# First windowed attention: another order of TensorE's products, a second key part on GpSimd

### What does this kernel compute?

```python
samp = samp.reshape(B, C, NW, NS)
k = _conv1x1(samp, Wk, bk).reshape(B * HEADS, HC, NW, NS).transpose(0, 2, 1, 3)
v = _conv1x1(samp, Wv, bv).reshape(B * HEADS, HC, NW, NS).transpose(0, 2, 1, 3)
...
attn = jnp.einsum('bwqc,bwcs->bwqs', wq, k)
bias = posembed[:, _RI, _CI].reshape(HEADS, NW, WS * WS, NS)
attn = attn.reshape(B, HEADS, NW, WS * WS, NS) + bias[None]
attn = jax.nn.softmax(attn, axis=-1).reshape(B * HEADS, NW, WS * WS, NS)
out = jnp.einsum('bwqs,bwcs->bwqc', attn, v)
```

### What does the change do?

TensorE's step puts products of one tile shape together: two groups of logits at a time, weightings 0 to 2 in a row, and the other products between. The short part (the 16 positions left over) takes place 3 of the seven, so places 3 to 5 of before move to 4 to 6; the accumulation ends at the last place. VectorE's and ScalarE's lists follow this order. The second part of the keys is made by GpSimd, ahead of the third, and no longer by ScalarE.

```diff
+        PLACES = (0, 1, 2, WHOLE, 3, 4, 5)
...
-            wide += [("logits", n, 0)] + [("k", n + AHEAD)] * (n + AHEAD < NW) + [("logits", n, g) for g in range(1, PAIRS)]
+            wide += [("logits", n, 0), ("logits", n, 1)] + [("k", n + AHEAD)] * (n + AHEAD < NW) + [("logits", n, 2), ("logits", n, 3)]
...
-            width = PAIRS * C if i < WHOLE else C
+            width = PAIRS * C if PLACES[i] < WHOLE else C
...
+                def second_part(n):
+
+                    pool.wait_ge(wide_out, wide_use["k", n] + 1)
+                    if n >= 2:
+                        pool.wait_ge(k_in[(n - 2) % STACKS], len(TERMS) * DMA * ((n - 2) // STACKS + 1))
+                    pool.tensor_copy(kparts[:, n % 2, 1], krest[:, n % 2]).then_inc(k_second, 1)
+
                 def third_part(n):
+                    second_part(n)
                     pool.wait_ge(k_second, n + 1)
...
# turn and weigh: part = PLACES[i] in place of i
-                                             turned[:, k % TURNED, C * g:C * g + C], start=(i == 0), stop=False)
+                                             turned[:, k % TURNED, C * g:C * g + C], start=(i == 0), stop=(i == PARTS - 1))
                     else:
 
-                        last = pe.matmul(ups[:, n % END], v_beyond[:, n % 2], turned[:, k % TURNED, 0:C], start=False, stop=True)
+                        last = pe.matmul(ups[:, n % END], v_beyond[:, n % 2], turned[:, k % TURNED, 0:C], start=False, stop=False)
...
# TensorE's step
                     logits(n, 0)
+                    logits(n, 1)
                     if n:
                         turn(old, 0)
                         turn(old, 1)
...
                         turn(old, 2)
+                    project_v(n, 0)
+                    if n:
                         weigh(old, 0)
-                    logits(n, 1)
+                        weigh(old, 1)
+                        weigh(old, 2)
+                    logits(n, 2)
+                    logits(n, 3)
                     if n:
-                        weigh(old, 1)
                         turn(old, 3)
                         turn(old, 4)
-                    logits(n, 2)
-                    project_v(n, 0)
-                    if n:
-                        weigh(old, 2)
-                    logits(n, 3)
+                    project_v(n, 1)
                     if n:
                         weigh(old, 3)
                         turn(old, 5)
                         turn(old, 6)
-                    project_v(n, 1)
-                    if n:
                         weigh(old, 4)
                         weigh(old, 5)
                         weigh(old, 6)
...
# VectorE's step
+                    biased(n, 0)
                     if n:
                         copy(old, 0)
-                    biased(n, 0)
+                    biased(n, 1)
                     if n:
                         scale(old)
...
                         rest_of_keys(n + AHEAD)
-                    biased(n, 1)
                     biased(n, 2)
...
# ScalarE's step
+                    exps(n, 0)
                     if n:
                         copy(old, 1)
-                    if n + AHEAD < NW:
-                        first_part(n + AHEAD)
-                    exps(n, 0)
                     for group, stage in finishing(n):
                         if stage == 0:
                             copy_scales(group)
+                    if n + AHEAD < NW:
+                        first_part(n + AHEAD)
+                    exps(n, 1)
+                    copy_v(n, 0)
                     if n:
                         copy(old, 3)
-                    exps(n, 1)
-                    copy_v(n, 0)
                     exps(n, 2)
+                    copy_v(n, 1)
                     if n:
                         copy(old, 5)
                     exps(n, 3)
-                    copy_v(n, 1)
-                    if n + AHEAD < NW:
-                        second_part(n + AHEAD)
```

More of the change, by code:

```diff
@@ L837, in turn @@
                         wait_turned(pe, *earlier(n, i, 2))
-                    if i < WHOLE:
+                    part = PLACES[i]
+                    if part < WHOLE:
                         for g in range(PAIRS):
-                            last = pe.transpose(tps[k % 2][:, C * g:C * g + C], prob[:, n % 2, g, C * i:C * i + C], ident[:])
+                            last = pe.transpose(tps[k % 2][:, C * g:C * g + C], prob[:, n % 2, g, C * part:C * part + C], ident[:])
                     else:
@@ L853, in weigh @@
                     wait_turned(pe, n, i)
-                    if i < WHOLE:
+                    part = PLACES[i]
+                    if part < WHOLE:
                         for g in range(PAIRS):
-                            last = pe.matmul(ups[32 * g:32 * g + 32, n % END], v[:, n % 2, i, 32 * g:32 * g + 32],
-                                             turned[:, k % TURNED, C * g:C * g + C], start=(i == 0), stop=False)
+                            last = pe.matmul(ups[32 * g:32 * g + 32, n % END], v[:, n % 2, part, 32 * g:32 * g + 32],
+                                             turned[:, k % TURNED, C * g:C * g + C], start=(i == 0), stop=(i == PARTS - 1))
                     else:
-                        last = pe.matmul(ups[:, n % END], v_beyond[:, n % 2], turned[:, k % TURNED, 0:C], start=False, stop=True)
+                        last = pe.matmul(ups[:, n % END], v_beyond[:, n % 2], turned[:, k % TURNED, 0:C], start=False, stop=False)
                     last.then_inc(weigh_mm, 1)
@@ L1035, in first_part @@
                                    ACT.Copy).then_inc(k_first, 1)
-                def second_part(n):
-                    act.wait_ge(wide_out, wide_use["k", n] + 1)
-                    act.activation(kparts[:, n % 2, 1], krest[:, n % 2], ACT.Copy).then_inc(k_second, 1)
                 def copy(n, i):
@@ L1100, in _ @@
                     first_part(n)
-                    second_part(n)
                 for n in range(NW):
```

### What did one profiled run look like?

One profiled execution on the slowest core, in us unless ns is written; L12 is line 12 of the kernel. 1 busy time (PEld: TensorE's weight loads), 2 busy tenths in 40 slices (PEclk: granted clock), 3 DMA queues, 4 the chain that ended last, 5 costly groups with the idle time before them and its releaser, 6 DMA issues. The chain is left out here.

```text
span 1474.0 us, 26520 instructions; the slowest of 8 cores (1467.3 to 1474.0 us)
## 1 busy us (share of the span) xinstructions
PE 1338.0 (91%) x10152; PEld 695.2 (47%) x10152; DVE 1043.9 (71%) x1912; ACT 931.9 (63%) x1444; POOL 215.6 (15%) x194
## 2 busy tenths in 40 slices
PE   3599639999999999999977599999999999989999
PEld 2455316666666666666645213333333333323444
DVE  5699746666766666766736597898898888833664
ACT  2499727777777777777734105666667666686552
POOL 4744322112112112112133000000000000000000
PEclk9799969999999999999989658999999999998999
DMA  9568597666766666665408850000000000000000
GB/s 234 222 196 237 174 207 170 155 161 146 172 142 160 157 156 151 154 159 143 114 10 191 202 134 1 6 1 6 2 5 7 1 18 17 1 6 28 6 6 12
DMA packets 136135, 150.12 MB, mean 102 GB/s; under 512 B 61920, under 2 KB 131496, under 8 KB 134600
## 3 DMA queue, kind: packets, MB, share of 16 engines
q1 hardware_dynamic: 135144, 147.64, 40.2%
q10 hardware_dynamic: 864, 0.77, 0.2%
HBM read 58.06 MB, written 31.31 MB: 61 GB/s over the span
## 5 line engine op out<-in xcount | busy, mean ns | idle before, releaser
L1663 DVE TENSOR_REDUCE maxima_of_parts<-max_ps 128x1 f32<-128x448 f32 x686 | 385.6, 617 | 49.1 <-PE max_ps L1548 42.2
L1686 ACT ACTIVATE weights<-s_ps 128x768 f32<-128x768 f32 (+1 forms) x400 | 308.6, 822 | 148.1 <-PE s_ps L1563 147.8
L1548 PE MATMUL max_ps<-k_stack,q_stack 96*128 96x448 bf16 (+1 forms) x728 | 240.8, 381 | 7.8 <-PEq L1176 7.4
L938 DVE CUSTOM_DVE_ANT_1 minus_logits<-logits_ps,bias_table 128x784 f32<-128x784 f32 x196 | 190.0, 970 | 33.0 <-PE logits_ps L817 32.9
L1563 PE MATMUL s_ps<-q_stack,k_stack 99*128 99x384 bf16 (+1 forms) x800 | 199.5, 335 | 6.7 <-ACT weights L1686 6.1
L1052 ACT ACTIVATE probs<-minus_logits,minus_max 128x784 f32<-128x784 f32 x196 | 185.2, 945 | 8.5 <-DVE minus_max L938 2.0
L1575 PE MATMUL sums_ps<-weights,values 128*32 128x384 f32 (+1 forms) x1600 | 175.7, 511 | 0.3 <-ACT weights L1686 0.3
L840 PE MATMUL turned_ps<-identity_w,probs 128*128 128x128 f32 x1176 | 169.1, 280 | 0.3 <-DVE probs_turned L706 0.3
L706 DVE COPY probs_turned<-turned_ps 128x512 f32<-128x512 f32 x196 | 115.6, 590 | 67.5 <-PE turned_ps L840 66.6
L840 PEld LDWEIGHTS turned_ps<-identity_w,probs 128*128 128x128 f32 x1176 | 128.8, 141 | 50.5 <-issue 43.0
L1548 PEld LDWEIGHTS max_ps<-k_stack,q_stack 96*128 96x128 bf16 (+1 forms) x728 | 66.9, 97 | 178.9 <-DVE maxima_of_parts L1663 133.4
(11 more groups left out here) (219 smaller groups left out, 1515.3 us busy)
## 6 DMA issues: line engine op xcount, KB each, us to landing
k_window_stack<-k_window_parts SPq DMA_DIRECT2D x294, 196.0 KB, 3.6
scratch_samples<-samples_sb SPq DMA_DIRECT2D x8, 2401.0 KB, 10.8
samp<-scratch_samples SPq DMA_DIRECT2D x49, 392.0 KB, 3.5
off_w_taps<-in_off_w_taps SPq DMA_DIRECT2D x14, 504.0 KB, 5.3
bias_table<-in_bias_table SPq DMA_DIRECT2D x1, 5408.0 KB, 40.2
q_window_stack<-scratch_qw_parts SPq DMA_DIRECT2D x42, 112.0 KB, 3.6
k_stack<-scratch_k_parts SPq DMA_DIRECT2D x42, 112.0 KB, 5.0
patch<-in_patches SPq DMA_DIRECT2D x4, 882.0 KB
```

The costliest lines, as they stand in the source:

```text
L938: dve.tensor_tensor_reduce(out=logit[:, g].rearrange("p (h r c) -> p h r c", h=2, c=RS), in0=wide_bank("logits", n, g)[:, :, 0:HS].rearran ...
L1548: last = pe.matmul(bank[size * place_of:size * place_of + size, 0:ROWT], qs[u][0:KD, j, first:first + size], ks[u][0:KD, j, keys], start=T ...
L1663: dve.tensor_reduce(most[:, half, i, kc:kc + 1], bank[:, 0:ROWT], AX.X, ALU.max).then_inc(max_out, 1)
L1686: act.activation(prob[:, k % RING, :, 0:width], sps[s % 2][:, :, 0:width], ACT.Exp, scale=float(HC ** -0.5)).then_inc(weights_ok, 1)
```

### How long did it take before?

| what | value |
|---|---|
| time, median of 3 runs (range) | 1476.71 us (1475.29 to 1476.96) |
| profiled execution: own time / span | 1475.77 us / 1474.0 us |
| busy over the span: PE, DVE, ACT, POOL | 91%, 71%, 63%, 15% |
| PE waits on L817 (logits), in total | 8.9 us, once, for DVE L1014, ahead of the first window |
| L938 DVE bias and maximum, 225 to 725 us | 183 times, mean 970 ns |
| L1052 ACT exponential, 225 to 725 us | 182 times, mean 945 ns |
| L1040 ACT second key part, 225 to 725 us | 45 times, mean 854 ns |
| granted TensorE clock, 195 to 215, 215 to 225, 745 to 775 us | 0.67, 0.75, 0.79 |

### Faster or slower?

New time over old: 0.9762, so faster.

The time falls from 1476.53 to 1440.68 us (median of 4 runs, 1440.05 to 1443.12). The ratio is 0.9762, with a 95% interval of 0.9745 to 0.9779. Some executions of every one of these kernels fall into a slower state; all ratios use the others alone.

What follows compares the result with a forecast made beforehand. The prediction took TensorE's product stream to bound the first attention. From 1476.7 us it took off 54 for shape changes and added 12 for a copy wait and 2 for start-up: 1437 us, 8 times in 10 between 1422 and 1458.

Steps and rivals of the forecast that it cites:

- TensorE alone bounds the stage: First attention, about 225 to 745 us: TensorE never idles, so its 49 windows of about 11.0 us set the length.
- Eight changes fewer per window at 0.14 us, 54 us: TensorE's stream, first attention: tile-shape changes fall from 14 to 6 per window, saving 54 us over 48 windows.
- Something comes back: End of each window: the last weighting waits for VectorE's longer copy of place 6, about 0.25 us, 12 us in all.
- GpSimd's second part: Key parts on GpSimd: an estimated 1 to 1.7 us more, on an engine 18% busy, two windows before needed.
- Start-up, 2 us more: Start-up of the stage: the change was expected to cost perhaps 2 us there.
- The sum: Whole kernel: 1476.7 - 54 + 12 + 2 = 1437 us.
- The way to the other side: Next window's transposes wait for group 3's late exponentials; with two wide banks 1.3 us a window, about 1485 us; slower: 0.06.

### Why was the prediction right, and the term that was too small?

The prediction said 1437 us (1422 to 1458) and faster with a chance of 0.91; measured were 1440.7 us. The main cause of the 36 us: the new order lets TensorE change its tile shape 6 times per window instead of 14, each change taken out was worth about 0.14 us, and TensorE was the engine that set the length of this stage. Part of that came back as a new wait of 0.41 us per window for the last copies.

- **TensorE alone bounds the stage.** Right. Moving only the second key part off ScalarE, which took ScalarE from 74 to 67% busy, left the time at a ratio of 1.0001 (0.999 to 1.0012); the new order without that move gave 0.9756, the whole gain.
- **Eight changes fewer per window at 0.14 us, 54 us.** Right. A window went from 11.05 to 10.32 us, and adding the 0.41 us of new waiting back, the eight changes are 1.14 us, 0.142 us each. That is a remainder, not a separate reading; the runs that put changes back are. With one weighting put between two groups of logits, which adds two changes and nothing else, the kernel took 1454.99 us, 13.4 us more, 0.14 us each by the time and 0.13 by the trace. With the short part back at the last place, which adds three changes between fp32 products, it took 23 us more, 0.15 to 0.16 us each. Setting the first transposes between the first two logit groups as well added only 7 us: in one kind of window its two changes cost 0.32 us, in another about 0.2, one window in four gains one change, not two (0.12 us), and in the fourth kind part of the price seems to fall into a wait of the key projection for its PSUM bank. The page TensorEngine Tiling (Array Packing) of the Trainium skill says under Key Properties that changing the tiling mode, not just the tile, drains the TensorE. The traces agree: products of one shape follow each other without loss over a change of bank, operands and source, and where a run put changes of shape back, 0.10 to 0.16 us was lost at each that nothing hid.
- **Something comes back: the last weighting waits for a copy that grew from 0.29 to 0.69 us, 0.25 us per window or 12 us.** The mechanism was right, the size too small. It is 0.41 us, 20 us in 48 windows, in two parts: about 0.31 us for VectorE's copy of the last place and 0.1 us for ScalarE's of the place before, which the estimate left out. With VectorE's last copy cut to a quarter of its columns, which leaves out the copy of three of the four groups of that part, the kernel took 1426.37 us, 15 us less.
- **GpSimd's second part is 1 to 1.7 us more work on an engine 18% busy, needed only two windows later.** Right in effect: it costs no time in the loop, and it is shorter than estimated. It takes 0.84 us, and the third part, which reads two inputs, 1.69. The GPSIMD Engine Reference of the Trainium skill says in its section Engine selection that operations with two inputs are about twice as slow as on VectorE and those with one input roughly at line rate; these rows are of that pattern: 0.84 us with one input and 1.69 with two, where VectorE's subtraction of the same 784 elements takes 0.96 us.
- **Start-up, 2 us more.** Wrong, though small: it costs nothing. From the first key projection to the first transposes it took 29.1 us before and 29.0 after, on the same core. Two effects cancel. The way to the first logits grew from 17.4 to 18.1 us, and to 18.0 with the second key part moved alone, while it stayed at 17.3 with the new order alone, so that is GpSimd's part. The way from there to the first transposes fell from 11.7 to 11.0 us.
- **The sum.** 54 - 12 - 2 = 40 us was forecast; 54.5 - 19.7 = 34.8 us is what the trace has, and 35.8 us was measured. Against the trace the forecast was 5 us too large: the wait was 8 us longer, and the changes (0.5 us) and the start-up (2 us) went the other way.
- **The way to the other side,** in which the exponentials end late, the next window's transposes wait for them, and that and the two wide banks cost 1.3 us a window (about 1485 us; with the forecast's other terms, 12 and 2 us, it would be 1499): the chain of exponentials was not seen. After the first window TensorE's transposes never waited for ScalarE, and with the last copy made short the time fell at once by the full 15 us, so that chain has still more slack than that. The banks may cost a little: one kind of window, one in four, is 0.15 us longer by the new order, where the key projection starts late, which is under 2 us in all.

What stays open: why one change costs 0.10 us and another 0.16, and what each single kind (128 to 64, 64 to 32 and so on) costs, since the readings come mostly from pairs and threes. The wait of the key projection for its bank was not tested by a run of its own.

### What carries over to other kernels?

Where TensorE is full and its stream mixes tile shapes, count the changes of shape per iteration and price one from the starts in the timeline: (start of the next shape minus start of this one) less what one more of the same shape adds. Then order the products in blocks of one shape as far as the banks and buffers let you, and give a short piece the place where its shape already stands. Look at the end of the block that was made: the last product now follows directly on what produces its input, and the hand-over through a copy (here 0.41 us of the 1.14 gained) is the next thing to shorten.

### What did the runs show of the hardware?

- A change between tile shapes (128 x 128, 128 x 64, 128 x 32) costs TensorE 0.10 to 0.16 us at full clock, where no wait hides it: 13.4 us for 2 x 48 of them, 0.21 us for two in one kind of window and 0.32 in another. A busy share of 100% hides it: before the change the profile showed TensorE busy for 100 us of 100, and yet 1.14 us of a window of 11.05 could be taken out without taking out a product.
- TensorE 99% busy in a denser stream kept its full clock: 1095 products in 100 us at a granted clock of 1.00, against 1019.
